# A round-pipelined layer stack: scatters one round later, router and shared products spread behind the wide layer's quarters

### Which function is being tuned?

```python
x = x + _layernorm(_L0_attn_ref(_layernorm(x), ...))     # 16 heads, causal
x = x + _layernorm(_L0_ffn_ref(_layernorm(x), ...))      # below
x = x + _layernorm(_L1_attn_ref(_layernorm(x), ...))     # recurrence
x = x + _layernorm(_L1_ffn_ref(_layernorm(x), ...))      # router, experts

def _L0_ffn_ref(x):                                      # width 512
    h = silu(x @ w1.T * s1) * (x @ w2.T * s2)
    h = gelu(h @ h1.T * s3)
    h = gelu(h @ h2.T * s4)
    return h @ w3.T * s5

def _L1_attn_ref(x, Wi, bi, Wh, bh):                     # over the batch axis
    h_new = tanh(x_t @ Wi.T + bi + h @ Wh.T + bh)

def _L1_ffn_ref(x):                                      # 32 experts, top 1
    shared_out = (silu(x @ sgw) * (x @ suw)) @ sdw
    logits = x @ gate_w
    topk_ids, score = argmax(logits), sigmoid(max(logits))
    xs = x * score                                       # sorted by expert
    routed = (silu(xs @ gw[e]) * (xs @ uw[e])) @ dw[e]
    return shared_out + routed
```

### What does the change do?

The scatter of a chunk's rows goes from the end of its router round to the next round, two descriptors at a time between GpSimd's low parts. TensorE runs the first quarter of the first wide layer ahead of the transposes of xn4, and has the logits and first shared product behind the second quarter, the second shared product behind the third, and the down product behind the fourth. ScalarE's list follows that order. VectorE applies the first norm (xn2) in the next round, between the statistics and the apply of y, and takes the second shared activation behind the router's top-1. SyncE issues the load of the residual x1v ahead of x1c. The parts left out below only add the argument z.

```diff
         def rounds(eng, step):
             def row(k, par):
                 return [v if not isinstance(v, int) or 0 <= v < NC else None for v in
-                        (k, k - 1, k - 2, k - 3, k - 4, k - 5)] + [par]
+                        (k, k - 1, k - 2, k - 3, k - 4, k - 5, k - 6)] + [par]
             for k in range(8):
                 step(*row(k, k % 2))
             with eng.Fori(0, (NC - 8) // 2) as i:
...
             def gate_up_weights(e):
                 sp.dma_start(wgu[:, e:e + 8, :], gate_up[e:e + 8].rearrange("e d i -> d e i")).then_inc(s["wgu"], 16)
 
-            def step(p, a, c, v, h, q, par):
+            def step(p, a, c, v, h, q, z, par):
+                if v is not None:
+                    wait(sp, s["x2"], v)
+                    sp.dma_start(x1v[:], chunk_of(x1_rows, v)).then_inc(s["xv"], 16)
                 if p is not None:
                     wait(sp, s["xn2"], p)
                     sp.dma_start(x1c[:], chunk_of(x1_rows, p)).then_inc(s[f"xc{par}"], 16)
-                if v is not None:
-                    wait(sp, s["x2"], v)
-                    sp.dma_start(x1v[:], chunk_of(x1_rows, v)).then_inc(s["xv"], 16)
                 if isinstance(p, int) and p == 1:
                     sp.dma_start(sgu[:], sh_gate_up).then_inc(s["wsh"], 16)
                     sp.dma_start(sd[:], sh_down.rearrange("(c p) d -> p c d", p=P)).then_inc(s["wsh"], 16)
...
                 wait_apart(pool, s["ve" + n], c + 1, s["const"])
                 pool.tensor_tensor(rs[n][:], ve[n][:], pow_half[:], ALU.pow).then_inc(s["rs" + n], 1)
 
-            def step(p, a, c, v, h, q, par):
+            def scatter(z, par, k0, k1):
+                if z is None:
+                    return
+                wait_apart(pool, s["pos"], z + 1, s["const"])
+                wait_apart(pool, s["rows"], z + 1, s["const"])
+                wait_apart(pool, s["sh_out"], z + 1, s["const"])
+                for k in range(k0, k1):
+                    pool.indirect_dma_start(out=sorted_d[:, :], out_offset=bass.IndirectOffsetOnAxis(
+                        ap=pos_i[par][:, k:k + 1], axis=0), in_=row_buf[1 - par][:, k, :], in_offset=None)\
+                        .then_inc(s[f"placed{1 - par}"], 16)
+
+            def step(p, a, c, v, h, q, z, par):
                 if v is not None:
                     rstd("y", v)
                 low_part(c, 0)
                 if v is not None:
                     rstd("x", v)
                 low_part(c, 1)
+                scatter(z, 1 - par, 0, CT // 2)
                 low_part(c, 2)
+                scatter(z, 1 - par, CT // 2, CT)
                 low_part(c, 3)
                 if h is not None:
                     rstd("h", h)
                     rstd("e", h)
                 if p is not None:
                     rstd("f", p)
-                if q is not None:
-                    wait_apart(pool, s["pos"], q + 1, s["const"])
-                    wait_apart(pool, s["rows"], q + 1, s["const"])
-                    wait_apart(pool, s["sh_out"], q + 1, s["const"])
-                    for k in range(CT):
-                        pool.indirect_dma_start(out=sorted_d[:, :], out_offset=bass.IndirectOffsetOnAxis(
-                            ap=pos_i[par][:, k:k + 1], axis=0), in_=row_buf[1 - par][:, k, :], in_offset=None)\
-                            .then_inc(s[f"placed{1 - par}"], 16)
+                if isinstance(q, int) and q == NC - 1:
+                    scatter(q, par, 0, CT)
 
             rounds(pool, step)
 
...
                         o = k * I + m * P
                         pe.matmul(bank[:, :], sgu[:, o:o + P], xn4T[:], start=True, stop=True).then_inc(s[done], 1)
 
+                first_layer(0)
                 if q is not None:
                     wait(pe, s["xn4"], q + 1)
                     wait(pe, s["hs"], min(q + 2, NC) if isinstance(q, int) else q + 2)
                     turn4(xn4[:], "p_xn4T")
-                first_layer(0)
+                first_layer(1)
                 if q is not None:
                     wait(pe, s["pos"], q)
                     wait(pe, s["xn4T"], q + 1)
...
                     else:
                         wait(pe, s["xn2T_low"], a)
                     turn4(xn2[:], "p_xn2T")
-                first_layer(1)
+                first_layer(2)
                 if q is not None:
                     shared(1)
-                first_layer(2)
                 if v is not None:
                     wait(pe, s["xn3"], v + 1)
                     if a is not None:
...
                     else:
                         wait(pe, s["xn4T"], q + 1)
                     turn4(xn3[:], "p_xn3T")
+                first_layer(3)
                 if q is not None:
                     wait(pe, s["shid"], IC * (q + 1))
                     for k in range(CT):
...
                             m_ = pe.matmul(main[2][:, k * P:(k + 1) * P], shid[:, m, k * P:(k + 1) * P], sd[:, m, :],
                                            start=(m == 0), stop=(m == IC - 1))
                     m_.then_inc(s["p_sd"], 1)
-                first_layer(3)
                 if v is not None:
                     wait(pe, s["xn3T"], v + 1)
                     wait(pe, s["step"], STEPS * v)
...
                             wait(act, s["p_h1"], HC * a)
                         act.activation(hT_part[0][0][:, m, :], hT[0][:, m, :], ACT.Copy).then_inc(s["h1_high"], 1)
 
+                middle(0)
                 if q is not None:
                     wait(act, s["p_xn4T"], q + 1)
                     wait(act, s["p_logit"], q)
                     wait(act, s["p_su"], IC * q)
                     act.activation(xn4T[:], turn[:, :], ACT.Copy).then_inc(s["xn4T"], 1)
-                middle(0)
+                middle(1)
+                shared(0)
                 if a is not None:
                     wait(act, s["p_xn2T"], a + 1)
                     wait(act, s["p_g"], HC * a)
                     act.activation(xn2T_part[0][:], turn[:, :], ACT.Copy).then_inc(s["xn2T"], 1)
-                shared(0)
-                middle(1)
+                middle(2)
                 shared(1)
-                middle(2)
                 if v is not None:
                     wait(act, s["p_xn3T"], v + 1)
                     act.activation(xn3T[:], turn[:, :], ACT.Copy).then_inc(s["xn3T"], 1)
+                middle(3)
                 if q is not None:
                     wait(act, s["p_sd"], q + 1)
                     act.activation(row_buf[1 - par][:, :, SHARED:SHARED + D],
                                    main[2][:, :].rearrange("p (k d) -> p k d", d=D), ACT.Copy).then_inc(s["sh_out"], 1)
-                middle(3)
                 if q is not None:
                     wait(act, s["top"], q + 1)
                     act.activation(tanh_top[:], top[:], ACT.Tanh, scale=0.5).then_inc(s["tanh_top"], 1)
...
                                       ALU.mult).then_inc(s["y"], 1)
                     dve.wait_ge(s["y"], v + 1)
                     stats("y", lambda k: y[:, k, :], v)
+                if a is not None:
+                    wait(dve, s["p_xn2T"], a)
+                    apply("f", xn2, lambda k: x1c[:, k, :], "xn2", a)
+                if v is not None:
                     apply("y", y, lambda k: y[:, k, :], "yn", v)
                     wait(dve, s["xv"], 16 * (v + 1))
                     wait(dve, s["x3"], v - 1)
...
                     dve.wait_ge(s["x2"], v + 1)
                     stats("x", lambda k: cur[:, k, :], v)
                 shared(0)
+                if v is not None:
+                    wait(dve, s["p_xn3T"], v)
+                    apply("x", xn3, lambda k: cur[:, k, :], "xn3", v)
                 if a is not None:
                     wait(dve, s["xn2T"], a + 1)
                     wait(dve, s["p_g"], HC * a)
                     dve.tensor_tensor(xn2T_part[1][:], turn[:, :], xn2T_part[0][:].bitcast(F32),
                                       ALU.subtract).then_inc(s["xn2T_low"], 1)
-                if v is not None:
-                    wait(dve, s["p_xn3T"], v)
-                    apply("x", xn3, lambda k: cur[:, k, :], "xn3", v)
-                shared(1)
                 if q is not None:
                     lg = route[:, 0:CT * E].rearrange("p (k e) -> p k e", e=E)
 
...
                     wait(dve, s["p_rank"], q)
                     dve.tensor_tensor(onehot[:], rtop[:], wide(first), ALU.is_equal).then_inc(s["onehot"], 1)
                     dve.wait_ge(s["onehot"], q + 1)
+                shared(1)
 
                 def gated():
                     if q is not None:
...
                         low_part(m - 1)
                 if a is not None:
                     low_part(HC - 1)
-                if p is not None:
-                    wait(dve, s["p_xn2T"], p)
-                    apply("f", xn2, lambda k: x1c[:, k, :], "xn2", p)
 
             rounds(dve, step)
 

...
```

### Where does the old version spend its time?

The page is one execution under the profiler, slowest core; times in us unless marked ns, Lnnn a source line. Parts: engine busy times, 40 slices in busy tenths (PEclk is TensorE's granted clock), DMA queues, the critical chain, the costliest instruction groups (busy, mean ns, idle before and its releaser), DMA issues. The chain is left out here.

```text
span 1949.5 us, 43352 instructions
## 1 busy us (share of the span) xinstructions
PE 1710.1 (88%) x12768; PEld 1243.4 (64%) x12768; DVE 1326.5 (68%) x4113; ACT 887.2 (46%) x1955; POOL 996.5 (51%) x1825
## 2 busy tenths in 40 slices
PE   4999999999999999858899999999999998568885
PEld 3666666666666666646777777777777776335553
DVE  6777777777777777644556666666666665547775
ACT  2655555555555555513444434444444443123332
POOL 5777777777777777722223333333333332227776
PEclk8999999999999999969999999999999998679997
DMA  1011111111111112010110000000001004124441
GB/s 38 10 50 49 49 43 38 40 49 49 49 49 49 49 49 93 13 34 17 54 55 28 28 28 28 28 27 27 27 27 32 22 23 154 68 95 122 122 120 35
DMA packets 78236, 95.72 MB, mean 49 GB/s; under 512 B 7046, under 2 KB 62995, under 8 KB 78160
## 3 DMA queue, kind: packets, MB, share of 16 engines
q1 hardware_dynamic: 70992, 77.91, 13.0%
q0 software_dynamic: 7168, 16.87, 2.4%
HBM read 53.14 MB, written 43.69 MB: 50 GB/s over the span
## 5 line engine op out<-in xcount | busy, mean ns | idle before, releaser
L648 ACT ACTIVATE wgu<-score 128x384 f32<-128x384 f32 x512 | 223.1, 489 | 99.3 <-PE score L472 94.1
L317 POOL TENSOR_SCALAR_AFFINE_SELECT wgu<-wgu 128x512 f32<-128x512 f32 x256 | 163.8, 640 | 154.4 <-ACT wgu L648 145.8
L1232 PE MATMUL main<-hT_high,h_high 128*128 128x512 f32 x512 | 230.9, 451 | 0.9 <-ACT hT_high L1441 0.9
L1234 PE MATMUL main<-hT_high,h_low 128*128 128x512 f32 x512 | 203.7, 398 | 0.0
L495 PE MATMUL outp<-wgu 128*64 128x256 f32 (+1 forms) x2048 | 197.1, 335 | 0.7 <-POOL wgu L317 0.6
L495 PEld LDWEIGHTS outp<-wgu 128*64 128x64 f32 x2048 | 128.2, 138 | 58.2 <-issue 17.3
L1143 POOL TENSOR_TENSOR hT_low<-wgu,hT_high 128x512 fp32r<-128x512 f32 x64 | 82.1, 1283 | 150.2 <-ACT wgu L1428 150.0
L1683 DVE SCALAR_TENSOR_TENSOR th<-th,main 128x512 f32<-128x512 f32 x64 | 43.9, 685 | 154.5 <-ACT th L1472 154.5
L1241 PE MATMUL main<-hT_low,h_high 128*128 128x512 f32 x512 | 138.5, 392 | 0.1
L529 PE MATMUL back<-wout,wgu 128*128 128x128 f32 x1024 | 131.8, 283 | 0.0
L790 DVE TENSOR_TENSOR wgu<-spread,wgu 128x512 f32<-128x512 f32 x128 | 87.0, 680 | 62.3 <-PE spread L515 57.3
(11 more groups left out here) (270 smaller groups left out, 4242.8 us busy)
## 6 DMA issues: line engine op xcount, KB each, us to landing
sorted_d<-row_buf SPq DMA_DIRECT2D x26, 772.0 KB, 3.7
xg<-sorted_d SPq DMA_DIRECT2D x48, 386.0 KB, 3.3
wgu<-in_gate_up SPq DMA_DIRECT2D x4, 2048.0 KB, 10.5
xa<-in_x SPq DMA_DIRECT2D x32, 128.0 KB, 3.5
xr<-in_x SPq DMA_DIRECT2D x32, 128.0 KB, 3.2
x_d<-x SPq DMA_DIRECT2D x32, 128.0 KB, 1.9
x1c<-x_d SPq DMA_DIRECT2D x16, 256.0 KB, 3.6
x1v<-x_d SPq DMA_DIRECT2D x16, 256.0 KB, 4.3
```

The costliest lines, as they stand in the source:

```text
L317: pool.affine_select(out=blocks, in_=blocks, compare_op=ALU.is_ge, fill=0.0, base=0, pattern=[[0, 4], [1, P]], channel_multiplier=-1).then ...
L648: act.activation(prob[:, h // 2 % (RING // 2), :, h % 2, :], score[h % BANKS][:, 0:SC].rearrange("p (c q) -> p c q", q=P), ACT.Exp).then_i ...
L1232: pe.matmul(main[m % 2][:, :], w[0][:, k, m * P:(m + 1) * P], src[0][:, k, :], start=(k == 0), stop=False)
L1234: pe.matmul(main[m % 2][:, :], w[1][:, k, m * P:(m + 1) * P], src[0][:, k, :], start=False, stop=False)
```

### What were the times without the change?

| what | before |
|---|---|
| median of 3 runs | 1957.85 us (1952.38 to 1959.6) |
| profiled execution | 1951.21 us, span 1949.5 us |
| TensorE matmul (PE) busy | 1710.1 us, 88% |
| TensorE weight load (PEld) busy | 1243.4 us, 64% |
| VectorE (DVE) busy | 1326.5 us, 68% |
| ScalarE (ACT) busy | 887.2 us, 46% |
| GpSimd (POOL) busy | 996.5 us, 51% |
| granted TensorE clock | 0.958 of full speed |

### What happened to the run time?

Faster: a run takes 2.9% less time than it did.

| what | before | after |
|---|---|---|
| median of 4 runs | 1955.12 us (1950.18 to 1959.6) | 1898.37 us (1896.7 to 1901.63) |
| ratio, 95% interval | | 0.9711 (0.9681 to 0.9742) |
| profiled execution | 1951.21 us, span 1949.5 | 1898.16 us, span 1896.4 |
| PE busy | 1710.1 us, 88% | 1695.4 us, 89% |
| DVE busy | 1326.5 us, 68% | 1331.5 us, 70% |

What follows compares the result with a forecast made beforehand. The prediction took TensorE to bound the mixing rounds: 1957.85 us less 42.9 us of waits and 2 us in the last rounds gave about 1913 us. It predicted 1912 us, range 1902 to 1925 us.

Steps and rivals of the forecast that it cites:

- Which waits go: In the mixing rounds, TensorE's waits for VectorE's shid (32.4 us in 12 rounds) and ScalarE's hs (10.5 in 14) go.
- What held shid back: GpSimd issues scatters until 1305.6, so VectorE idles 3.16 us for brs_y; shid ends 3 us after TensorE ran dry.
- Where the moved work lands: Four scatters of 1.3 us fit GpSimd's gaps of 3 to 5 us; shid ready at 9.9 us, asked for at 12.0.
- What the waits are worth: In the mixing rounds, 32.4 + 10.5 = 42.9 us of waits go; hardly more, with no matmul added or removed.
- The ends: The last rounds gain 1 to 3 us; up to 1 us may come back as small new waits at the copy.
- The rival: TensorE without pauses is granted clock 0.90 instead of 0.98 over some 700 us of rounds: about 1973 us; slower chance 0.03.

### Why was the prediction right in its mechanism and too small in its sum?

The main cause of the 56.75 us (1955.12 to 1898.37) is that TensorE no longer stands still for 3 us in each round ahead of the second product of the shared expert. With nothing but a pause of 2.7 to 3.0 us put back at that place, the changed kernel took 1952.46 us, 54.1 us more and level with the kernel before (ratio 0.9993, 0.9974 to 1.0012). That pause cost its length and also TensorE's clock. That the two times are level is partly chance: in the ten full rounds the pause brought back 41.3 of 52.6 us, and the rest came back in the rounds at both ends. The missing 11 us of the full rounds are most likely the second wait that went, 0.7 to 0.8 us a round for ScalarE's copy hs of the recurrence's output; no run put it back alone.

- **Which waits go.** The forecast named two, for VectorE's shid (the activation of the shared expert) and for ScalarE's hs, 42.9 us in all. Right: in the full rounds of the changed kernel TensorE is busy 100.00 of 100 us.
- **What held shid back.** The forecast said that GpSimd's scatters delay brs_y (the factor of y's norm), and with it VectorE's chain up to shid. Right, and it is the larger part: with only the scatters moved, the kernel before took 1921.78 us, 33.6 us less; with only them put back, the changed one took 1939.66 us, 41.3 us more.
- **Where the moved work lands.** The forecast saw room for it. Right for the full rounds: they take 44.4 us, and shid ended 9.8 us after the start of the hs copy and was asked for at 11.5 us (9.9 and 12.0 had been counted); before, it ended at 12.8 and was asked for at 9.9. One reason given was inexact: a quarter of the wide layer already stood between the first and the second shared product, and what is new is one more quarter ahead of the first.
- **What the waits are worth.** This step failed: "no matmul is added or removed, so more than the waits is hardly to be had". It took the waits as all that the pauses cost. The window it read, 1300 to 1400 us, showed a clock of 1.00, and though it gave the mean of the rounds as 0.98 it took nothing back for that. That window held no fall by chance; a neighbouring one, 1100 to 1200 us, had 0.95. In ten full rounds the clock fell six times to its lower level in or behind the pause, which made those rounds 1.2 to 2.7 us longer, 10.3 us together. The ten rounds after hold no fall. This term was missing from the sum, and the trace of the kernel before showed it: full rounds of two lengths, about 50.2 and 48.6 us. The Trainium skill, in "TensorE: Matmul & The Clock Gate", section "What's actually happening", says that a gate halves TensorE's clock by default and that activity releases it; the falls behind the pause agree with it.
- **A second part of the same step.** A pause costs more than its recorded wait. The rounds without a fall went from 48.61 to 44.38 us, 4.23 us, for 3.73 us of recorded waits in two pauses. A single pause put into the changed kernel made a round 1.69 us longer where it was recorded at 1.43 us, and 3.10 us longer where it was recorded at 2.84 us, so 0.26 us more in both. Over ten rounds the forecast missed 5.9 us beside the falls, of which two pauses at 0.26 us would be 5.2.
- **The ends.** One to 3 us had been forecast as gained in the last rounds. The three last rounds with hs gained 5.3 us, but 2.3 us went again before the last stage and 3.1 us in the first rounds. There TensorE waited 3.5 and 3.1 us for xn with its clock at 1.00; now it waits 4.3 and 3.9 us for xn2T_low (the low part of the transposed xn2), and its clock fell to 0.50 behind both. Together with 0.7 us of the last stage the ends gave 0.6 us.
- **The rival.** The strongest way to the other side was that a TensorE without pauses is granted less clock. It went the other way: 1.00 in the full rounds, and the falls of the full rounds came with the pauses.

The forecast gained 44.9 us, 42.9 of waits and 2 at the ends; the two profiled executions differ by 53.1 us. In the ten full rounds 36.4 us of the named waits went, and 16.2 us more came than was forecast, 10.3 with the falls of the clock and 5.9 beside them. The other 6.5 us of waits and the 2 us lie outside these rounds, where only 0.6 us came. So two misses partly cancel in the sum. The medians differ by 56.75 us, 3.6 us more than the profiled executions, as the profiled execution of the kernel before was 3.9 us under its median. The kernel before differs more from run to run (1946.77 to 1960.25 us in 16 runs, against 1896.7 to 1901.63 in 4), and its time goes with the mean clock of the run: 1946.8 to 1947.0 us in three runs at 0.963, 1959.3 to 1960.3 us in three at 0.953 to 0.954. How many of the full rounds had a fall in each run is not on record.

### What carries over to other kernels?

When TensorE bounds a stage, a pause that returns every round is to be priced by the length of whole rounds, not by the recorded wait: compare rounds with each other, and look at the granted clock in windows of a few us behind each pause and not in one of 100 us. A semaphore chain through a lightly loaded engine (GpSimd was busy 34 of 100 us here) is held up by whatever stands ahead of it in that engine's list, so slow issue work belongs behind the small operation that others wait for. A move worth 33.6 us by itself can be worth 41.3 us when taken out of the finished kernel, as other waits stand right behind the one that is measured. And a run that puts one pause back is to be compared round by round too: its total came level here with the kernel before, its full rounds did not.

### What did the runs show of the hardware that was not expected?

- A pause of 2.7 to 3.0 us in every round made TensorE's clock fall in six of the thirteen rounds that had it, and a pause of 1.4 us at the same place in none. Between the two it happened too: once behind a wait of 1.86 us, with only the scatters moved, and twice behind a wait of 2.1 us that came 2 us behind one of 1.2 us, with only the scatters put back. Nor does length alone decide: waits of 3.5 and 3.1 us in the first rounds of the kernel before left the clock at 1.00. The same pause left some rounds at 47.47 us and made one 50.47 us. The section "What's actually happening" of "TensorE: Matmul & The Clock Gate" in the Trainium skill says, of the first matmuls of a kernel, that how many run at the lower clock varies from run to run. No run here shows what picks the round.
- VectorE's apply of four 128 x 128 f32 tiles took 1.12 us beside a low part of GpSimd in its last 0.3 us alone, 2.00 us beside one low part of GpSimd, and 2.94 us beside two. Part of this only moves: in the changed kernel the low part meets the add behind that apply, which took 1.50 us there and 0.69 us in the kernel before, with GpSimd idle. The longer apply is 1.4 us of the second wait, of 2.1 us, that came with the scatters put back. The Trainium skill, in "GPSIMD Engine Reference", section "1. Specifications", says that GpSimd and VectorE share their SBUF interfaces and contend for some VectorE instructions, those with two SBUF inputs among them; these durations agree with it, though the sharing was not tried by itself.
